# Relational layers: x parked in DRAM during the gathers, its room used for gathered tiles; bin numbers packed eight to a word

**Profiler page.** The page is one execution under the profiler, slowest core; times in us unless marked ns, Lnnn a source line. Parts: engine busy times, 40 slices in busy tenths (PEclk is TensorE's granted clock), DMA queues, the critical chain, the costliest instruction groups (busy, mean ns, idle before and its releaser), DMA issues. The chain is left out here.

```text
span 1606.5 us, 19302 instructions
## 1 busy us (share of the span) xinstructions
PE 1442.2 (90%) x5488; PEld 787.0 (49%) x5495; DVE 1019.8 (63%) x1999; ACT 557.8 (35%) x1437; POOL 848.2 (53%) x1009
## 2 busy tenths in 40 slices
PE   3998767397999999998899899899999969999995
PEld 2774222375666666667444344344444434444441
DVE  8762877646988888887845112399733338994341
ACT  2444800335777777774200111463000036410000
POOL 2887750216777777772034000256577725557774
PEclk9999878698999999999999999999999999999999
DMA  7000040014444454453630000049977733786776
GB/s 257 26 24 29 27 36 2 17 48 122 127 126 124 120 129 123 119 122 130 243 131 1 1 0 0 15 149 316 327 246 209 209 80 124 251 305 182 210 210 182
DMA packets 139354, 204.91 MB, mean 128 GB/s; under 512 B 72608, under 2 KB 74144, under 8 KB 139296
## 3 DMA queue, kind: packets, MB, share of 16 engines
q0 software_dynamic: 40832, 124.59, 26.5%
q1 hardware_dynamic: 98016, 79.52, 15.8%
q10 hardware_dynamic: 448, 0.08, 0.0%
HBM read 147.31 MB, written 56.83 MB: 127 GB/s over the span
## 5 line engine op out<-in xcount | busy, mean ns | idle before, releaser
L1537 DVE SCALAR_TENSOR_TENSOR counts_by_dst<-ps,comp,counts_by_dst 128x512 f32<-128x512 f32 x336 | 222.3, 744 | 32.3 <-ACT counts_by_src L1582 30.6
L1622 PE MATMUL ps<-basis,h_cols 128*128 128x512 f32 x512 | 222.8, 598 | 1.4 <-PEq L1217 1.4
L1116 ACT ACTIVATE hot_y<-hot,slot 128x128 f32<-128x128 f32 x608 | 185.0, 388 | 0.1
L1013 POOL DMA_INDIRECT h_cols<-up_table,nodes x152 | 147.3, 969 | 44.0 <-issue 21.6
L1178 PEld LDWEIGHTS ps<-hot_y,msg 128*128 128x128 f32 x1216 | 159.7, 197 | 21.5 <-issue 1.4
L1178 PE MATMUL ps<-hot_y,msg 128*128 128x128 f32 x1216 | 162.1, 277 | 0.0
L1622 PEld LDWEIGHTS ps<-basis,h_cols 128*128 128x128 f32 x512 | 98.2, 192 | 124.3 <-issue 121.0
L737 POOL TENSOR_TENSOR rstd<-rstd,minus_half 128x1 f32<-128x1 f32 x32 | 17.3, 542 | 259.0 <-DVE rstd L728 259.0
L1064 DVE TENSOR_TENSOR counts_by_dst<-counts_by_dst,ps 128x1024 f32 x77 | 94.0, 1220 | 47.8 <-PE ps L1180 47.6
L1180 PE MATMUL ps<-hot_y,msg 128*128 128x384 f32 x304 | 123.9, 489 | 0.0
L497 DVE TENSOR_SCALAR hot_room<-node_no,src_f 128x512 bf16<-128x512 f16 x304 | 89.4, 370 | 49.6 <-PE ps L681 49.4
(11 more groups left out here) (296 smaller groups left out, 2494.5 us busy)
## 6 DMA issues: line engine op xcount, KB each, us to landing
rel_table<-counts_by_dst SPq DMA_DIRECT2D x16, 1024.0 KB, 6.1
rel_table<-counts_by_dst SPq DMA_DIRECT2D x8, 1280.0 KB, 6.5
rel_table<-counts_by_src SPq DMA_DIRECT2D x4, 2048.0 KB
basis<-in_L_gnn_basis SPq DMA_DIRECT2D x8, 1024.0 KB, 10.1
rel_table<-counts_by_dst SPq DMA_DIRECT2D x8, 768.0 KB, 3.5
edge_slots<-zeros SPq DMA_DIRECT2D x10, 512.0 KB, 6.5
hidden<-edge_slots SPq DMA_DIRECT2D x76, 64.0 KB, 2.6
weights<-in_L_gnn_W SPq DMA_DIRECT2D x4, 1024.0 KB, 13.1
```

Source lines behind the costliest of these rows:

```text
L1013: pool.indirect_dma_start(out=G[:, r, q, :], out_offset=None, in_=v.up_table, in_offset=bass.IndirectOffsetOnAxis(ap=nodes[r][:, q:q + 1], ...
L1116: last = act.activation(hot_y[b][:, q, m, :], hot[r][:, q, :], ACT.Copy, scale=slot[r][:, q, 4 + m:5 + m])
L1537: dve.scalar_tensor_tensor(row, ps[:, 4 * (t % 2) + b, :], comp[:, layer, k:k + 1], row, ALU.mult, ALU.add).then_inc(dve_mix, 1)
L1622: last = pe.matmul(ps[:, 4 * (t % 2) + b, :], hT[:, k, t * P:(t + 1) * P], basis[:, b, k, :], start=(k == 0), stop=(k == KT - 1))
```

**Old kernel.**

- median of 3 runs (lowest to highest): 1610.04 us (1608.1 to 1611.53)
- profiled execution: its own time, span: 1608.26 us, 1606.5 us
- table stage of relational layer 1 on the chain: 1307.8 to 1440.4 us
- gather stage of layer 1, to PE's last matmul: 1440.5 to 1597.5 us
- bank sums, `L1646 PE` (weight load and matmul each count as one): 25.2% of the span on the chain of layer 1
- one gather, `L1492 POOL DMA_INDIRECT`: 0.95 us busy
- DMA queue q0 (gathers) and q1 (other): 124.59 MB and 79.52 MB

**Reference program.**

```python
h = relu(layernorm(x)); x = x + L2(h)         # Chebyshev, two convolutions
h = relu(layernorm(x)); x = x + L3(h)         # relational, below
def rel_graph_conv(h):                        # twice; relu after the first
    hb   = einsum('nd,bdo->bno', h, basis)    # 4 bases
    m    = sum_b comp[etype, b] * hb[b][src]  # 8 relations
    agg  = segment_sum(m * norm, dst, 1024)
    return agg + bias + h @ loop_w
```

**Patch.** The region that holds x (16 KB a partition) becomes places 24 to 31 of the gather ring, so 24 pairs (48 tiles) are early and the ring holds 64 tiles. To free it, SP copies x to DRAM bin by bin at the end of the Chebyshev block, and in layer 1 reads it back (2 MB) once PE has used 96 tiles; the bias is added to x afterwards, behind the last one-hots. PE no longer loads four bin numbers every four pairs: ten words with eight 3-bit numbers each are loaded at once, and before each pair two register operations take out the lowest number and shift the word.

```diff
@@ build_program
+    x_parked = nc.dram_tensor("x_parked", [N, D], F32).ap()
+        v.WORD, v.WORDS = 8, 10
+        v.list_words = sb("list_words", [P, v.WORDS], I32)
@@ cheb_block
-    LIST_STEPS = 30
+    LIST_STEPS = 39
             sp.wait_ge(table_set, 16 * BINS // 2)
+            for t in range(BINS):
+                sp.wait_ge(row_step, 2 * (BINS + t + 1))
+                sp.dma_start(v.x_parked[t * P:(t + 1) * P, :], x[:, t, :]).then_inc(parked, 16)
+            sp.wait_ge(parked, 16 * BINS)
...
+                by_word = code_f[:, 0:v.WORDS * v.WORD].rearrange("p (w k) -> p w k", k=v.WORD)
+                step(dve.tensor_copy(code_f[:], v.list_bin[:]))
+                step(dve.scalar_tensor_tensor(word_f[:], by_word[:, :, v.WORD - 1], float(BINS), by_word[:, :, v.WORD - 2], ALU.mult, ALU.add))
+                for k in range(v.WORD - 3, -1, -1):
+                    step(dve.scalar_tensor_tensor(word_f[:], word_f[:], float(BINS), by_word[:, :, k], ALU.mult, ALU.add))
+                step(dve.tensor_copy(v.list_words[:], word_f[:]))
@@ relational_layer
-    EARLY = 20
+    EARLY = 24
     RING = EARLY + 8
-    places = [rows_room[:, n, :] for n in range(16)] + [more_room[:, n, :] for n in range(16)] + [h[:, n, :] for n in range(BINS)]
+    places = ([rows_room[:, n, :] for n in range(16)] + [more_room[:, n, :] for n in range(8)] + [x[:, n, :] for n in range(BINS)]
+              + [more_room[:, n, :] for n in range(8, 16)] + [h[:, n, :] for n in range(BINS)])
+    X_PLACE = 24
+    X_FREE = 2 * RING + X_PLACE + BINS
@@ sync
         if layer == 1:
+            sp.wait_ge(tile_summed, X_FREE + HOTS)
+            for t in range(BINS):
+                sp.dma_start(x[:, t, :], v.x_parked[t * P:(t + 1) * P, :]).then_inc(x_back, 16)
@@ vector
         one_hots(0, HOTS)
-        if layer == 1:
-            for t in range(BINS):
-                dve.tensor_tensor(x[:, t, :], x[:, t, :], bias[:, layer, :], ALU.add).then_inc(bias_added, 1)
         with dve.Fori(1, HOT_STEPS) as i:
             one_hots(i, HOTS)
         one_hots(HOT_STEPS, HOTS // 2)
+        if layer == 1:
+            dve.wait_ge(x_back, 16 * BINS)
+            for t in range(BINS):
+                dve.tensor_tensor(x[:, t, :], x[:, t, :], bias[:, layer, :], ALU.add).then_inc(bias_added, 1)
@@ tensor
+        pe.load(words, v.list_words[0:1, :])
         pe.sem_inc(tile_summed, HOTS)
...
         for pair in range(PAIRS):
-            if pair % BANKS_SET == 0:
-                pe.load(bins, v.list_bin[0:1, pair:pair + BANKS_SET])
-                at = [pe.snap(reg, min_val=0, max_val=BINS - 1) for reg in bins]
+            word = words[pair // v.WORD]
+            pe.reg_alu(bin_reg, word, BINS - 1, ALU.bitwise_and)
+            pe.reg_alu(word, word, 3, ALU.logical_shift_right)
+            at = pe.snap(bin_reg, min_val=0, max_val=BINS - 1)
```

More of the change, by code:

```diff
@@ L109, in build_program @@
         v.rel_table = rel_table
+        v.x_parked = x_parked
         v.ps = ps
@@ L1221, in cheb_block @@
         list_no = c.enter_context(nc.sbuf_tensor("list_no", [P, v.PAIRS], F32))
-        code_f = c.enter_context(nc.sbuf_tensor("code_f", [P, v.PAIRS], F32))
+        code_f = c.enter_context(nc.sbuf_tensor("code_f", [P, 80], F32))
+        word_f = c.enter_context(nc.sbuf_tensor("list_word_f", [P, v.WORDS], F32))
         code_i = c.enter_context(nc.sbuf_tensor("code_i", [P, v.PAIRS], I32))
@@ L1230, in cheb_block @@
         low_i = c.enter_context(nc.sbuf_tensor("low_i", [P, BINS], I32))
-        list_step, list_no_set, table_set = (nc.alloc_semaphore(name=f"cheb_{n}") for n in ("list_step", "list_no_set", "table_set"))
+        list_step, list_no_set, table_set, parked = (nc.alloc_semaphore(name=f"cheb_{n}") for n in ("list_step", "list_no_set", "table_set", "parked"))
         (norm_step, rooted, norm_ready, rows_ready, turned, kept, projected, scaled, summed, row_step, affine_in, affine_step, bias_added) = (
@@ L1300, in list_pairs @@
                 step(dve.tensor_tensor(ranked, ranked, pair_code.unsqueeze(1).to_broadcast([P, v.PAIRS, v.PAIRS]), ALU.mult))
-                step(dve.tensor_reduce(code_f[:], ranked, AX.X, ALU.add))
-                step(dve.tensor_copy(code_i[:], code_f[:]))
+                step(dve.tensor_reduce(code_f[:, 0:v.PAIRS], ranked, AX.X, ALU.add))
+                step(dve.tensor_copy(code_i[:], code_f[:, 0:v.PAIRS]))
                 step(dve.memset(v.list_bin[:], 0))
@@ L1306, in list_pairs @@
                 step(dve.tensor_tensor(v.list_tile[:], code_i[:], code_i[:], ALU.add))
-                step(dve.tensor_scalar(code_f[:], list_no[:], low_total, None, ALU.is_ge))
-                step(dve.tensor_scalar(code_f[:], code_f[:], 64.0, 64.0, ALU.mult, ALU.add))
-                step(dve.tensor_copy(v.list_need[:], code_f[:]))
+                step(dve.tensor_scalar(code_f[:, 0:v.PAIRS], list_no[:], low_total, None, ALU.is_ge))
+                step(dve.tensor_scalar(code_f[:, 0:v.PAIRS], code_f[:, 0:v.PAIRS], 64.0, 64.0, ALU.mult, ALU.add))
+                step(dve.tensor_copy(v.list_need[:], code_f[:, 0:v.PAIRS]))
+                by_word = code_f[:, 0:v.WORDS * v.WORD].rearrange("p (w k) -> p w k", k=v.WORD)
[4 more added lines that the diff above has]
+                step(dve.tensor_copy(v.list_words[:], word_f[:]))
                 assert steps[0] == LIST_STEPS
@@ L1405, in relational_layer @@
     HOTS = 16
-    EARLY = 20
+    EARLY = 24
     RING = EARLY + 8
-    BANKS_SET = 4
     HOT_STEPS = TILES // HOTS
-    assert TILES == HOT_STEPS * HOTS + HOTS // 2 and PAIRS % BANKS_SET == 0 and EARLY % 4 == 0
+    assert TILES == HOT_STEPS * HOTS + HOTS // 2 and EARLY % 4 == 0 and PAIRS <= v.WORD * v.WORDS
     SHARED = BINS // 2
@@ L1435, in relational_layer @@
     late_room = v.by_dst[:].rearrange("p a n -> p (a n)").rearrange("p (g d) -> p g d", d=D)
-    places = [rows_room[:, n, :] for n in range(16)] + [more_room[:, n, :] for n in range(16)] + [h[:, n, :] for n in range(BINS)]
+    places = ([rows_room[:, n, :] for n in range(16)] + [more_room[:, n, :] for n in range(8)] + [x[:, n, :] for n in range(BINS)]
+              + [more_room[:, n, :] for n in range(8, 16)] + [h[:, n, :] for n in range(BINS)])
+    X_PLACE = 24
+    X_FREE = 2 * RING + X_PLACE + BINS
+    assert X_FREE <= TILES <= 4 * RING + X_PLACE
     assert len(places) == 2 * EARLY
@@ L1448, in relational_layer @@
     (turned, kept, based, act_term, dve_mix, pool_mix, hot_set, tile_summed,
-     row_step, out_done, bias_added, table_seen) = (sem(n) for n in (
+     row_step, out_done, bias_added, table_seen, x_back) = (sem(n) for n in (
          "turned", "kept", "based", "act_term", "dve_mix", "pool_mix",
-         "hot_set", "tile_summed", "row_step", "out_done", "bias_added", "table_seen"))
+         "hot_set", "tile_summed", "row_step", "out_done", "bias_added", "table_seen", "x_back"))
     blk = c.enter_context(nc.Block())
@@ L1590, in _ @@
     def _(pe):
-        bins = [pe.alloc_register(f"rel{layer}_bin{k}") for k in range(BANKS_SET)]
+        words = [pe.alloc_register(f"rel{layer}_word{k}") for k in range(v.WORDS)]
+        bin_reg = pe.alloc_register(f"rel{layer}_bin")
         def turn(t):
@@ L1645, in _ @@
                 pe.wait_ge(hot_set, n + 1)
-                pe.matmul(ps[:, bass.ds(at[pair % BANKS_SET], 1), :], hot[n % HOTS], gathered(pair, q),
+                pe.matmul(ps[:, bass.ds(at, 1), :], hot[n % HOTS], gathered(pair, q),
                           start=False, stop=False, skip_group_check=True).then_inc(tile_summed, 1)
```

**After the run.** New time over old: 0.9882, so faster.

The changed kernel takes 1589.35 us (median of 4 runs, 1588.41 to 1594.63) beside 1609.12 us for the kernel before (4 runs): a ratio of 0.9882, 95% interval 0.9857 to 0.9907. The profiled executions are 1588.41 and 1608.26 us, their spans 1586.7 and 1606.5 us, so the two traces differ by 19.8 us, as much as the medians.

A forecast was written before the change was run, and what follows sets the result against it. The prediction took PE and POOL to bound each gather stage in turn, its end set by the last store plus 112 late gathers. Gaining 8 us a layer, 16 together, gave 1610 - 16 = 1594 us, range 1588 to 1603.

The forecast's parts named there:

- the layer's end followed the last store plus the late gathers at 1.25 us each: End of each layer's gather stage: set by the table's last store plus 112 late gathers at 1.25 us.
- eight gathers, 10.0 us, fit before the last store had landed: Before each layer's last store: POOL idled 11.7 us in layer 1, 12.7 in layer 0, so 10.0 us of gathers fit.
- they make the store land 2 us later: At each layer's last table store: the moved gathers' DMA traffic makes it land later, costing 2 us.
- The 0.88 busy: DMA engines while the last store is under way: already 0.88 busy at 314 GB/s, before 2 MB of gathers come.
- 8 us are gained in a layer, 16 in all: Both layers' gather stages: 10.0 us moved less 2 us for the later store gains 8 us each, 16 together.
- the later bias additions merely hidden: Layer 1's bias adds to x, moved later: should be hidden, with no time counted for them.
- PE's own work caps the gain near 12 us a layer: Gather stages: PE bounds nearly as much; its 9.4 us of waits, with refilling after each, cap gain near 12 us a layer.
- parking x, the list steps, reading x back and the register operations are hidden: Around the gather stages: copying x out and back (2 MB), nine list steps and PE's register operations add no time.
- The way to a slower kernel: Register operations before each pair delay its weight load: 0.2 us for 2 x 76 pairs adds 30 us, 1624 us; slower 0.06.

**Why the prediction was right, and where its terms were off.**

The forecast was 1594 us in a range of 1588 to 1603, faster with a chance of 0.88; measured were 1589.35 us, near the lower bound. The main cause of the 19.8 us is the one named: eight gathers a layer run in the time in which POOL had waited for the last table store, so the last gather of each layer lands earlier and PE no longer stands waiting for it. On a chip where the kernel before took 1612.0 us, the changed kernel with 40 tiles early instead of 48 took 1608.0 us, and with 44 it took 1599.9. Moving the eight gathers gives about 16 us of the 19.8; the rest, about 3.5 us, comes from something that the prediction did not count, the place of the bias additions.

- That the layer's end followed the last store plus the late gathers at 1.25 us each: right. In the kernel before, PE waited for landings for 7.5 us of layer 0 and 9.4 us of layer 1; after, for 0.9 us in layer 0 and not at all in layer 1. (After the last landing came two weight loads and two matmuls, 1.99 us, and not one matmul.)
- That eight gathers, 10.0 us, fit before the last store had landed: right. POOL's idle time there fell from 12.7 and 11.7 us to 3.7 and 3.9 us.
- That they make the store land 2 us later: right in size, for a reason that was in part misread. The first late gather started 1.0 us later behind the store's issue in layer 0 (6.1 us became 7.1) and 2.2 us later in layer 1 (4.9 became 7.1). The 0.88 busy that the prediction gave for the time of the last store is the mean of 20 us that end before layer 1's last store was issued; in the 2 us just ahead of it the engines were 0.08 busy, and the store landed in 4.1 us. The gathers that now run beside it made that 6.0 us. That 2 us came out near is partly luck.
- That 8 us are gained in a layer, 16 in all: this is the term that was mis-sized. Layer 0 gave 8.4 us (10.0, less 1.0 for the later store and 0.6 for a later last landing), layer 1 gave 12.2 us, and 0.8 us were given back in between. Two things made layer 1 larger.
- The step that missed is the one that called the later bias additions merely hidden, and so put their move at nothing. At the end of the stage they cost almost nothing, but where they had stood they had a price: eight DVE additions beside layer 1's first late gather made that gather take 4.82 us instead of 0.95, and all 111 behind it came 3.9 us later. With these additions alone moved to the end, the kernel before fell from 1612.0 to 1608.6 us. I had read the waits ahead of that gather, and not its own duration. The prediction's own sum would have shown it: 4.9 us to the first late gather and 111 more at 1.25 us put the last one at 143.6 us behind the store, and the trace has it at 147.8. The Trainium skill, "SBUF — State Buffer", section "Who interferes with whom", says that a DVE instruction with two SBUF inputs contends with a GpSimd instruction that reads SBUF; the early case is in line with it (4.82 us beside 4.90 us of additions, in a gather whose row numbers lie in SBUF). The same section of the Trainium skill also tells of a probe in which `tensor_tensor`, the operation of these additions, did not stall DMA, and infers the reason; the late case is near that (1.38 us for one gather beside 5.04 us of additions, and 0.95 us for the next), the early one is not. Why the same additions block at one place and hardly at the other stays open.
- The rest of what layer 1 gained, about 1 us, is the last landing: 7.2 us behind its gather before, 6.2 us after (1569.45 to 1575.68, where PE took up the pair).
- That PE's own work caps the gain near 12 us a layer: right, though the part above PE's waits of 9.4 us stood on no row. Layer 1's stage fell from 157.1 us to 144.8 us of PE work, and with the last eight gathers of each layer left out it was still 144.5 us. The slack on the other side is as small: with twelve matmuls a layer left out (10.3 us of PE) the kernel took 1590.6 us, because PE then waited 9.0 us for landings in layer 1.
- That parking x, the list steps, reading x back and the register operations are hidden: right. The changed kernel with 40 tiles early has all of these and took 1608.0 us; the kernel before with only the additions moved has none of them and took 1608.6 us. Reading x back took up to 11.7 us from issue to landing without a wait of PE behind it; and with the bin numbers loaded four at a time again the ratio to the kernel before was 0.9886 against 0.9882. The way to a slower kernel, 0.2 us a pair for the register operations, did not come about; no row had shown that price.
- The 0.8 us given back: the first eight pieces of PE's products with the bases in layer 1 took 4.68 us where they had taken 3.88. In both traces PE stands idle for 6.6 us between the layers, the granted clock falls meanwhile from 1.00 to 0.50 (the lower level, 1.2 GHz), and it rises again only after PE has resumed, at 1307.85 us before and 1299.42 us after. It was 0.50 in the 2 us ahead of each of these two stretches, before and after (us, PE busy, granted clock, DMA share, GB/s), and 1.00 in those behind them; worked out from their means, it came back about 4.4 us behind PE's first piece in the kernel before, and 6.0 us behind it in the changed one:

```profile
1312.00:1314.00 2.00, 2.00 (x6) 0.93 0.17 66
...
1304.00:1306.00 2.00, 2.00 (x4) 0.64 0.00 1
```

The same pieces took 3.4 to 4.5 us in the traces of the other six kernels, so the 0.8 us are not shown to come from the change.

**What to carry to other kernels.**

When a producer and a consumer of nearly equal length end together, look for the time in which the slower one only waits: moving eight of its 152 items there paid their full 10 us a layer, less 1 to 2 us by which the transfer it had waited for came later. Compute the other engine's own total first, since it is where the gain stops: here it stopped it after one step, and a further cut in either engine alone brought little or nothing. And compare the duration of a single instruction with the mean of its group, beside what the other engines run at that moment; a stall can sit in the first of 112, where neither the waits nor the mean shows it. A sum of first start, count and spacing that misses the measured last start, here by 4.2 us, points to it.

**What the runs showed of the hardware.**

An indirect gather on POOL that started while DVE ran eight back-to-back additions with both inputs in SBUF took 4.82 us and ended 0.8 us after them, against 0.95 us alone. Gathers already following each other at 1.25 us lost far less beside the same additions: one gather took 1.38 us in the changed kernel, 1.43 us in the changed kernel with 44 tiles early, and 1.15 us in the kernel before with the additions moved to the end. The runs do not show what tells the two cases apart.

A 1 MB store issued when the DMA engines were 0.08 busy landed in 4.1 us; with gathers running on until 3.2 us behind its issue, and the engines 0.90 busy or more up to 1438 us, it landed in 6.0 us. A stream of gathers of 256 KB each kept its 1.25 us from one to the next while 2 MB more were read beside it, with the engines 0.83 and 0.81 busy in the two stretches of 20 us from 1520 us on.
